# Earlier loads, deeper rings and a share on ScalarE at the end of a recurrent layer with a mixture of experts

### What is the reference?

```python
route = zeros_like(probs).at[arange(n)[:, None], topi].set(topv)   # two experts a row
mid = relu(einsum('nd,edh->neh', t, W1) + b1)
eout = einsum('neh,ehd->ned', mid, W2) + b2
moe_out = einsum('ne,ned->nd', route, eout)
g = silu(moe_out @ W_out + b_out)
x = x + s * g
```

### What was edited?

W_out is now loaded once the last step has done the first 8 of its 32 products with W1, and the first four blocks of x after the first 16, into the parts of W1's home that are free by then; the first four blocks of s follow after all 32, and blocks four to seven of x and s right after the last store to y_scr has been issued. The rings of x, s and the gathered rows have eight places in place of four. x shares its semaphores with the loads at the start of the kernel, and both gathers of a block count on one semaphore. The first share, yg1 * rw1, moves from VectorE to ScalarE, two blocks ahead and into a ring of two. (NX is 8, NT 16, NS 15. The declarations of semaphores are cut.)

```diff
--- before.py
+++ after.py
@@ -222,16 +222,16 @@
     hg0 = sb("hg0", (128, 4, D), BF16, MID)
 
     wout_t = sb("wout_t", (128, 8, D), BF16, H1)
-    xe = [sb("xe%d" % i, (128, D), F32, H1 + 16384 + 4096 * i) for i in range(4)]
-    se = [sb("se%d" % i, (128, D), BF16, H1 + 32768 + 2048 * i) for i in range(4)]
-    ob = [sb("ob%d" % i, (128, D), F32, H1 + 40960 + 4096 * i) for i in range(2)]
-    gsl = [sb("gsl%d" % i, (128, D), BF16, H1 + 49152 + 2048 * i) for i in range(2)]
-    boutb = sb("boutb", (1, D), BF16, H1 + 53248)
-    yg1 = [sb("yg1%d" % i, (128, D), BF16, H2 + 2048 * i) for i in range(4)]
-    yg2 = [sb("yg2%d" % i, (128, D), BF16, H2 + 8192 + 2048 * i) for i in range(4)]
-    mt1 = sb("mt1", (128, D), F32, H2 + 16384)
-    moe = [sb("moe%d" % i, (128, D), BF16, H2 + 20480 + 2048 * i) for i in range(2)]
-    moeT = [sb("moeT%d" % i, (128, D), BF16, H2 + 24576 + 2048 * i) for i in range(2)]
+    xe = [sb("xe%d" % i, (128, D), F32, H1 + 16384 + 4096 * i) for i in range(NX)]
+    se = [sb("se%d" % i, (128, D), BF16, H1 + 49152 + 2048 * i) for i in range(NX)]
+    boutb = sb("boutb", (1, D), BF16, LOW + 16384)
+    yg1 = [sb("yg1%d" % i, (128, D), BF16, H2 + 2048 * i) for i in range(8)]
+    yg2 = [sb("yg2%d" % i, (128, D), BF16, H2 + 16384 + 2048 * i) for i in range(8)]
+    mt1 = [sb("mt1%d" % i, (128, D), F32, H2 + 32768 + 4096 * i) for i in range(2)]
+    moe = [sb("moe%d" % i, (128, D), BF16, H2 + 40960 + 2048 * i) for i in range(2)]
+    moeT = [sb("moeT%d" % i, (128, D), BF16, H2 + 45056 + 2048 * i) for i in range(2)]
+    ob = [sb("ob%d" % i, (128, D), F32, H2 + 49152 + 4096 * i) for i in range(2)]
+    gsl = [sb("gsl%d" % i, (128, D), BF16, H2 + 57344 + 2048 * i) for i in range(2)]
 
     off = [LOW + 44224]
 
...
@@ -391,26 +390,35 @@
                 e.wait_ge(v_tr, r // 2 + 1)
                 e.dma_start(out=y_scr[i * 512:(i + 1) * 512, :].rearrange("(b p) d -> p b d", p=128),
                             in_=ytm).then_inc(s_yst, 16)
+
+            def end_x(n):
+                e.dma_start(out=xe[n % NX], in_=x_own[n * 128:(n + 1) * 128, :]).then_inc(s_x[n % NX], 16)
+
+            def end_s(n):
+                e.dma_start(out=se[n % NX], in_=s_scr[n * 128:(n + 1) * 128, :]).then_inc(s_se[n % NX], 16)
+
+            e.wait_ge(p_w1, 32 * (NS - 1) + 16)
+            for n in range(4):
+                end_x(n)
+            e.wait_ge(s_sst, 16 * NT)
             e.wait_ge(p_w1, 32 * NS)
-            for tau in range(2):
-                e.dma_start(out=xe[tau], in_=x_own[tau * 128:(tau + 1) * 128, :]).then_inc(s_xe[tau], 16)
-                e.wait_ge(s_sst, 16 * NT)
-                e.dma_start(out=se[tau], in_=s_scr[tau * 128:(tau + 1) * 128, :]).then_inc(s_se[tau], 16)
+            for n in range(4):
+                end_s(n)
             r = tr_no["o", NS - 1, 3]
             e.wait_ge(a_tr, (r - 1) // 2 + 1)
             e.wait_ge(v_tr, r // 2 + 1)
             e.dma_start(out=y_scr[(NS - 1) * 512:NS * 512, :].rearrange("(b p) d -> p b d", p=128),
                         in_=ytm).then_inc(s_yst, 16)
+            for n in range(4, NX):
+                end_x(n)
+                end_s(n)
             for tau in range(NT):
-                n = tau + 2
-                if n < NT:
-                    if n >= 4:
-                        e.wait_ge(v_o, n - 3)
-                    e.dma_start(out=xe[n % 4], in_=x_own[n * 128:(n + 1) * 128, :]).then_inc(s_xe[n % 4], 16)
-                    e.dma_start(out=se[n % 4], in_=s_scr[n * 128:(n + 1) * 128, :]).then_inc(s_se[n % 4], 16)
                 e.wait_ge(v_o, tau + 1)
                 e.dma_start(out=y_out[tau * 128:(tau + 1) * 128, :], in_=ob[tau % 2]
                             ).then_inc(s_out[tau % 2], 16)
+                if tau + NX < NT:
+                    end_x(tau + NX)
+                    end_s(tau + NX)
             e.wait_ge(s_out[0], 16 * (NT // 2))
             e.wait_ge(s_out[1], 16 * (NT // 2))
 
@@ -528,22 +536,25 @@
                     e.indirect_dma_start(w2h[:, 2 * d:2 * d + 2].rearrange("p a k f -> p (a k f)"), None, w2d,
                                          bass.IndirectOffsetOnAxis(ap=widx[:, i, d:d + 1], axis=0),
                                          bounds_check=last_w, oob_is_err=False).then_inc(s_w2n[d], 16)
-            e.wait_ge(p_w1, 32 * NS)
+            e.wait_ge(p_w1, 32 * (NS - 1) + 8)
             e.dma_start(out=wout_t, in_=w_outd).then_inc(s_wout, 16)
+            e.wait_ge(s_sst, 16 * NT)
             e.dma_start(out=boutb, in_=b_out_d).then_inc(s_bout, 16)
             e.wait_ge(s_yst, 16 * NS)
             e.wait_ge(v_sl, 1)
             for tau in range(NT):
-                if tau >= 4:
-                    e.wait_ge(v_moe, tau - 3)
-                e.indirect_dma_start(yg1[tau % 4], None, y_scr,
+                if tau >= 8:
+                    e.wait_ge(a_m1, tau - 7)
+                e.indirect_dma_start(yg1[tau % 8], None, y_scr,
                                      bass.IndirectOffsetOnAxis(ap=sli[:, 0, tau:tau + 1], axis=0),
                                      bounds_check=last_y, oob_is_err=False
-                                     ).then_inc(s_g1[tau % 4], 16)
-                e.indirect_dma_start(yg2[tau % 4], None, y_scr,
+                                     ).then_inc(s_g[tau % 8], 16)
+                if tau >= 8:
+                    e.wait_ge(v_moe, tau - 7)
+                e.indirect_dma_start(yg2[tau % 8], None, y_scr,
                                      bass.IndirectOffsetOnAxis(ap=sli[:, 1, tau:tau + 1], axis=0),
                                      bounds_check=last_y, oob_is_err=False
-                                     ).then_inc(s_g2[tau % 4], 16)
+                                     ).then_inc(s_g[tau % 8], 16)
 
 
         def tensor_program(e):
@@ -1011,12 +1022,24 @@
                         gather_evict(i + 1, 2)
             result_evict(NS - 1, 0)
             result_evict(NS - 1, 2)
+
+
+            def first_share(tau):
+                e.wait_ge(s_g[tau % 8], 32 * (tau // 8 + 1))
+                if tau >= 2:
+                    e.wait_ge(v_moe, tau - 1)
+                e.activation(mt1[tau % 2], yg1[tau % 8], AF.Copy, scale=rw1[:, tau:tau + 1]).then_inc(a_m1, 1)
+
+            first_share(0)
+            first_share(1)
             for tau in range(NT + 1):
                 if tau < NT:
                     e.wait_ge(p_mt, tau + 1)
                     if tau >= 2:
                         e.wait_ge(p_out, tau - 1)
                     e.activation(moeT[tau % 2], bank_bf(6 + tau % 2), AF.Copy).then_inc(a_mt, 1)
+                if tau + 2 < NT:
+                    first_share(tau + 2)
                 if tau > 0:
                     u = tau - 1
                     e.wait_ge(p_out, u + 1)
@@ -1350,26 +1373,20 @@
 
 
             def combine(tau):
-                b = tau % 4
-                e.wait_ge(s_g1[b], 16 * (tau // 4 + 1))
-                if tau > 0:
-                    e.wait_ge(v_moe, tau)
-                e.tensor_scalar(mt1, yg1[b], rw1[:, tau:tau + 1], None, ALU.mult).then_inc(v_mt1, 1)
-                e.wait_ge(s_g2[b], 16 * (tau // 4 + 1))
+                e.wait_ge(a_m1, tau + 1)
                 if tau >= 2:
                     e.wait_ge(p_mt, tau - 1)
-                e.wait_ge(v_mt1, tau + 1)
-                e.scalar_tensor_tensor(moe[tau % 2], yg2[b], rw2[:, tau:tau + 1], mt1,
+                e.scalar_tensor_tensor(moe[tau % 2], yg2[tau % 8], rw2[:, tau:tau + 1], mt1[tau % 2],
                                        ALU.mult, ALU.add).then_inc(v_moe, 1)
 
             def finish_rows(tau):
-                b = tau % 4
+                b = tau % NX
                 e.wait_ge(a_sg, tau + 1)
-                e.wait_ge(s_se[b], 16 * (tau // 4 + 1))
+                e.wait_ge(s_se[b], 16 * (tau // NX + 1))
                 if tau >= 2:
                     e.wait_ge(s_out[tau % 2], 16 * (tau // 2))
                 e.tensor_tensor(ob[tau % 2], gsl[tau % 2], se[b], ALU.mult).then_inc(v_gs, 1)
-                e.wait_ge(s_xe[b], 16 * (tau // 4 + 1))
+                e.wait_ge(s_x[b], 16 * (NJ // NX + tau // NX + 1))
                 e.wait_ge(v_gs, tau + 1)
                 e.tensor_tensor(ob[tau % 2], ob[tau % 2], xe[b], ALU.add).then_inc(v_o, 1)
```

More of the change, by code:

```diff
@@ L310, in build_nc @@
         s_wout, s_bout = sem("s_wout"), sem("s_bout")
[L311 to L314, removed]
+        s_se = [sem("s_se%d" % i) for i in range(NX)]
+        s_g = [sem("s_g%d" % i) for i in range(8)]
         s_out = [sem("s_out%d" % i) for i in range(2)]
@@ L327, in build_nc @@
             "a_af", "a_c0h", "a_ch", "a_yt", "a_s", "a_edl")]
-        a_w1, a_w2, a_tr, a_mt, a_sg = [sem(n) for n in ("a_w1", "a_w2", "a_tr", "a_mt", "a_sg")]
+        a_w1, a_w2, a_tr, a_mt, a_sg, a_m1 = [sem(n) for n in (
+            "a_w1", "a_w2", "a_tr", "a_mt", "a_sg", "a_m1")]
         v_dec, v_zero, v_zarg, v_lt, v_plo, v_pz, v_em, v_elo = [sem(n) for n in (
```

(4 more changed lines are left out.)

### Where does the old version spend its time?

How to read it: one execution, slowest core, us unless ns; L and a number is a source line. 1 busy time by engine, 2 the same in 40 slices (tenths; PEclk the granted TensorE clock), 3 DMA queues, 4 the chain that set the end, 5 groups by cost and what they waited for, 6 DMA issues and landing times.

```text
span 1661.8 us, 26270 instructions; the slowest of 8 cores (1627.4 to 1661.8 us)
## 1 busy us (share of the span) xinstructions
PE 1502.0 (90%) x11663; PEld 797.9 (48%) x11678; DVE 590.9 (36%) x901; ACT 494.3 (30%) x603; POOL 285.3 (17%) x390
## 2 busy tenths in 40 slices
PE   3998999997899999699999699989999989987487
PEld 1554445543644545544445454464444464447233
DVE  3866578553420211421121321142011142125367
ACT  4876633333420111421110321142111042125233
POOL 2433211222200100300100210030010030011440
PEclk9999999999699999699999689979999969985699
DMA  9999903573469889748979819946988960003797
GB/s 236 278 270 283 209 21 71 98 144 77 102 127 163 167 152 166 153 115 153 166 148 165 178 41 157 179 133 126 158 173 140 168 150 26 1 26 78 192 314 229
DMA packets 55600, 246.42 MB, mean 148 GB/s; under 512 B 13502, under 2 KB 13758, under 8 KB 47552
## 3 DMA queue, kind: packets, MB, share of 16 engines
q0 software_dynamic: 25968, 163.65, 54.9%
q1 hardware_dynamic: 26928, 76.16, 13.5%
q10 hardware_dynamic: 2592, 4.94, 0.8%
HBM read 601.22 MB, written 32.51 MB: 381 GB/s over the span
## 4 chain that ended last, share of the span: by engine, by line
PE 79%; DMA 8%; DVE 4%; issue 3%; ACT 2%; POOL 2%; another core or an unknown queue 1%; SPq 0%; DVEq 0%; ACTq 0%; POOLq 0%
PE ps_all L832 29%; PE ps_all L809 27%; PE ps_all L561 16%; PE ps_all L554 4%; DMA hg<-h_scr,tok 3%; DVE mid L1332 2%; DMA xst<-x_pre 2%; PE ps_all L777 1%; DMA xst<-x_own 1%; DMA w1h<-w1d 1%; ACT xnp L885 1%; DVE ob L1371 1%; DVE moe L1362 1%; POOL hg L483 1%
## 5 line engine op out<-in xcount | busy, mean ns | idle before, releaser
L809 PE MATMUL ps_all<-hgT,w1h 128*128 128x0 bf16 x3840 | 515.3, 283 | 23.8 <-issue 10.2
L832 PE MATMUL ps_all<-mid,w2h 128*128 128x0 bf16 x3840 | 495.0, 280 | 17.5 <-issue 13.7
L809 PEld LDWEIGHTS ps_all<-hgT,w1h 128*128 128x128 bf16 x3840 | 260.4, 101 | 264.6 <-issue 23.5
L832 PEld LDWEIGHTS ps_all<-mid,w2h 128*128 128x128 bf16 x3840 | 253.1, 101 | 243.3 <-issue 17.6
L1332 DVE TENSOR_SCALAR mid<-ps_all,b1s 128x512 bf16<-128x512 f32 x240 | 173.6, 748 | 397.3 <-PE ps_all L809 345.6
L998 ACT ACTIVATE mid<-ps_all,b1s 128x512 bf16<-128x512 f32 x240 | 159.3, 687 | 426.7 <-PE ps_all L809 402.9
L1340 DVE TENSOR_SCALAR yT<-ps_all,b2s 128x512 bf16<-128x512 f32 x60 | 45.1, 751 | 467.1 <-PE ps_all L832 467.1
L1006 ACT ACTIVATE yT<-ps_all,b2s 128x512 bf16<-128x512 f32 x60 | 41.2, 687 | 421.2 <-PE ps_all L832 421.2
L528 POOL DMA_INDIRECT w2h<-w2d,widx x56 | 55.3, 988 | 476.0 <-PE ps_all L832 476.0
L523 POOL DMA_INDIRECT w1h<-w1d,widx x28 | 27.8, 993 | 468.5 <-PE ps_all L809 468.5
L1039 DVE BATCH_NORM_STATS2 bst<-xst 128x6 f32<-128x512 f32 x128 | 81.0, 675 | 36.9 <-DMA xst<-x_pre 19.9
(11 more groups left out here) (188 smaller groups left out, 1090.0 us busy)
## 6 DMA issues: line engine op xcount, KB each, us to landing
xst<-x_pre SPq DMA_DIRECT2D x48, 512.0 KB, 11.4
y_scr<-ytm SPq DMA_DIRECT2D x15, 1024.0 KB
xst<-x_own SPq DMA_DIRECT2D x16, 512.0 KB, 9.2
w1h<-w1d POOLq DMA_DIRECT2D x8, 1024.0 KB, 15.3
w2h<-w2d POOLq DMA_DIRECT2D x8, 1024.0 KB, 11.4
xe<-x_own SPq DMA_DIRECT2D x16, 512.0 KB
y_out<-ob SPq DMA_DIRECT2D x16, 512.0 KB
h_scr<-hb ACTq DMA_DIRECT2D x16, 256.0 KB, 8.4
```

The source lines that it names most:

```text
L809: ins = e.matmul(bank(4 + f % 4).shape_from_register(sr), w1h[:, f // 4, kc, (f % 4) * 128:(f % 4 + 1) * 128], hgT[:, kc, :].shape_from_re ...
L832: ins = e.matmul(bank(d % 2).shape_from_register(sr), w2h[:, d, fc, :], mid[:, fc, :].shape_from_register(sr), start=(fc == 0), stop=(fc = ...
```

### How fast was the old version?

| | before |
|---|---|
| time, median of 3 runs | 1663.55 us (1657.47 to 1723.62) |
| profiled execution, its own time | 1663.65 us |
| its span, slowest core (core 1) | 1661.8 us |
| spans of the eight cores | 1627.4 to 1661.8 us |
| busy: TensorE, VectorE, ScalarE, GpSimd | 90%, 36%, 30%, 17% of the span |
| DMA traffic over the span | 246.42 MB, mean 148 GB/s |

### What was predicted before the run?

It took TensorE's 4.71 us per block to bound the kernel's end: 13.3 us less, perhaps 4 us saved by earlier loads, about 2 us given back, about -15 us in sum. Forecast 1648 us, range 1635 to 1661.

### Did it help?

New time over old: 1.0087, so slower.

The changed kernel is slower, by under one per cent: 1677.58 us in the median (1667.52 to 1831.78) against 1661.34 us for the kernel before beside it (1657.47 to 1723.62). The ratio is 1.0087 with a 95% interval of 1.0045 to 1.0129, about 14.5 us. The forecast was 1648 us.

What follows compares the result with a forecast made beforehand.

Steps and rivals of the forecast that it cites:

- All fifteen block intervals were to shrink: End of the kernel, sixteen row blocks: fifteen intervals fall from 5.60 us to TensorE's 4.71, 13.3 us less.
- The transfers were to allow it: After the last y_scr store: about 27 MB at 299 GB/s done by about 1639, before TensorE's pace ends at about 1648.
- The 3 MB of x and s beside the first gathers: Start of the row blocks: x and s queued beside the first gathers give back about 2 us of the saving.
- Loading W_out, x and s earlier: Last step: TensorE meets less traffic there, saving perhaps 4 us.
- The strongest way to a slower end: Row blocks: 3 MB hold up first gathers about 10 us, ScalarE waits in order, blocks stay at 5.60 us; about 1672 us.

### Why was the prediction wrong?

The forecast was 15 us faster, the outcome about 14.5 us slower (ratio 1.0087, 1.0045 to 1.0129). **The main cause is the depth of the prefetch: x and s of blocks 4 to 7, and gathers up to eight blocks ahead, are moved while the first blocks still wait for their own rows and for their output stores.** The run that shows it shortened both and kept the rest of the change: two executions took 1659.48 and 1664.39 us, against 1659.91 us for the kernel before beside them, and the end of the median core, from the last store but one to y_scr on, fell from 144.0 to 136.4 us. (The median core: medians over the eight cores of the profiled execution, between marks in their timelines; a block's mark is its product with s on VectorE.)

*All fifteen block intervals were to shrink from 5.60 us to TensorE's 4.71, 13.3 us in all.* This step failed, in its reach. From block 8 on it came true: 37.7 us for eight intervals is 4.71 each, where the kernel before took 42.5. It took two things: with the share put back on VectorE these late blocks took 41.4 us, and with the share on ScalarE but gathers only four blocks ahead 41.9, as waits on output stores then reach into them (5.6 us of them on one core). The first seven intervals went the other way, from 38.6 to 41.4 us, because there the transfers set the pace. Even with both prefetches shortened the fifteen intervals of the median core took some 77 us (37.8 and 39.6) and not 70.7; on one core whose windows were read the DMA engines were 0.90 to 1.00 busy for 60 us of that.

*The transfers were to allow it, since 27 MB at 299 GB/s end before TensorE does.* This is the thought behind the failed step. It summed the whole end and did not ask when each block's bytes move. The total was in time; the order was not. On the slowest core the DMA engines were 0.96 busy before the first product with W_out and 0.30 busy in the last 26 us. What a deep ring fetches early for later blocks is taken from the first blocks' gathers and output stores: with only the x and s burst removed the first block came 4.4 us earlier and blocks 1 to 8 took 3.7 us longer; with only the gathers shortened the first block stayed late and blocks 1 to 8 took 4.4 us less. Only both together gave both, 19.5 and 37.8 us.

On a core without other unexplained waits the wait for the first gathers grew from 10.0 to 14.5 us when x and s stood beside them, and with that burst removed the median core had its first block after 19.2 us again. The Trainium skill's page "DMA: Bandwidth & Descriptors", section "Queues, rings and completion order", says that each DMA engine takes turns between the queues it has work for, a packet at a time; by that rule gathers on one queue share the engines with x and s waiting on another, and these traces agree.

*The 3 MB of x and s beside the first gathers were to cost 2 us.* The term was mis-sized: the first block came 4.8 us later, 23.6 us after the first gather in place of 18.8, and with blocks 4 to 7 of x and s not loaded early 4.4 of these went away.

*Loading W_out, x and s earlier was to save 4 us.* No row stood behind the 4 us, and the sign was wrong. The last step became longer, from 26.4 to 29.4 us. The chain of the slowest core shows TensorE standing in that step with nothing to wait for that the chain names (start, us, what):

```profile
1516.57 3.86 issue
...
1524.36 3.75 issue
...
1531.94 4.10 issue
```

That is 11.7 us; the kernel before had two such waits on its slowest core:

```profile
1528.42 6.05 issue
...
1538.31 3.28 issue
```

The DMA queues tell what TensorE waited for: its next instructions. In each of the three waits queue 8, whose packets the profile calls instructions, moved one packet of 16 KB, amid the loads. The second wait of the changed kernel in the timeline of TensorE, and the queues during it, 1524.36 to 1528.11 (packets, MB, share of 16 engines):

```profile
1520.67 3.69 PE L843 MATMUL ps_all<-mid,w2h 128*128 128x0 bf16 x123
1528.11 3.83 PE L843 MATMUL ps_all<-mid,w2h 128*128 128x0 bf16 x127 [3.75 <-issue]
```

```profile
q1 hardware_dynamic: 474, 1.03, 74.8%
q8 instruction: 1, 0.02, 1.5%
```

The eight profiles hold 162 such waits of over 0.7 us in the last step, at two or three places of the program that lie 252 and 254 of TensorE's matmuls and weight loads apart; every one ended 0.9 to 1.8 us after a packet of queue 8 had landed. Loads begun earlier stand beside one such packet more: the waits of a core come to 8.7 us in the median in place of 5.7, which is the 3.0 us that the step lost. With the loads put behind the step's products with W1 again the waits came to 4.9 us and the step took 25.8, but then the last store to y_scr met the loads, and the first gather came 8.9 us after that store in place of 5.8. The cost moved and did not go away.

*The strongest way to a slower end, 1672 us, named late gathers and blocks that stay at 5.60 us.* Its first half is what happened, its second is not: the late blocks did speed up. It came to nearly the measured time with half its reason, which is luck.

The slowest core lost more than the median one: the largest sum of a core over the end went from 144.3 to 156.0 us, the median from 138.5 to 144.0. Core 5 of the changed kernel shows what comes on top, waits of ScalarE between the first blocks with no releaser on the core (us in total, times, longest us):

```profile
ACT gsl L1048 <- remote: 8.1, 1, 8.1
ACT moeT L1040 <- remote: 7.8, 1, 7.8
```

They stood on cores 4 to 7 alone. On cores 0 to 3, which had none, the median of the end rose from 137.9 to 143.3 us, so the crowding and the longer last step cost some 5 us without them. On cores 4 to 7 it rose from 138.5 to 147.6. How much of the 14.5 us these waits make up in the executions that have no trace stays open.

### What carries over to other kernels?

A sum of bytes over a stage says whether the transfers fit, not whether the first consumer gets its data in time: ask of each block which transfers stand beside its own when it needs them. A deeper ring is not free where the DMA engines are near full; here four blocks ahead kept them 0.90 to 1.00 busy for 60 us, and eight made the start late and the tail idle. When the same bytes move anyway, taking them out of one stretch can put them in the next, so follow a removed cost to the next mark before it is counted. And when an engine stands with nothing to wait for, look whether an instruction packet moved in that time: loads put beside a long run of small products here held up TensorE's own instructions.

### What did the runs show of the hardware?

ScalarE and TensorE stood still between the first blocks with nothing to wait for that the profile names. On core 3 of the kernel with x and s not loaded early, one product with W_out took from 1575.98 to 1587.08 us in place of the usual 3.63, its matmuls issued in small pieces while GpSimd issued gathers (timeline; the first and last line are the final operations of two neighbouring blocks):

```profile
1571.01 1.23 DVE L1385 TENSOR_TENSOR ob<-gsl,se 128x1024 f32<-128x1024 bf16 x1 [6.53 <-issue]
...
1575.98 2.15 PE L569 MATMUL ps_all<-wout_t,moeT 128*128 128x512 bf16 x8
...
1579.21 0.81 PE L569 MATMUL ps_all<-wout_t,moeT 128*128 128x512 bf16 x3 [1.08 <-issue]
...
1582.12 0.96 PE L569 MATMUL ps_all<-wout_t,moeT 128*128 128x512 bf16 x2 [2.10 <-issue]
...
1584.31 0.58 PE L569 MATMUL ps_all<-wout_t,moeT 128*128 128x512 bf16 x1 [1.23 <-issue]
...
1585.77 1.31 PE L569 MATMUL ps_all<-wout_t,moeT 128*128 128x512 bf16 x2 [0.88 <-issue]
...
1589.06 1.23 DVE L1385 TENSOR_TENSOR ob<-gsl,se 128x1024 f32<-128x1024 bf16 x1 [14.30 <-ACT gsl L1045]
```

Waits of ScalarE with no releaser on its core, 1.0 to 15.9 us in all on a core, stood on 15 of 40 cores in the five profiles with gathers eight blocks ahead and on 1 of 24 in the three with four. All 16 cores were of one die in their profile, cores 4 to 7 in the changed kernel and cores 0 to 3 in the others; the other die had none. What sets them is open; no run here isolated it.

Two queues of the page carry instructions (queue, kind: packets, MB, share of 16 engines):

```profile
q8 instruction: 92, 1.51, 0.4%
q14 instruction: 21, 0.17, 0.0%
```

The Trainium skill's page "Runtime: NRT & Kernel Launch", section "Instruction fetch mechanics", says that each engine's instructions are refilled in blocks of 16 KiB over a DMA queue of its own and that this is mostly hidden. The size agrees for queue 8, 1.51 MB in 92 packets. Hidden it is not everywhere: beside the loads in the last step TensorE stood up to 6.1 us until such a packet had landed. The waits between the first blocks are another matter. In 21 of the 23 waits of ScalarE of over 0.7 us with no releaser on its core no packet of either queue moved, nor in the product of 11 us above, so a late refill is not what they show.
